# Second attention hop: another place for the score spreading, 12 filler matmuls instead of 24, and three of eight final scalings on VectorE

**Trace summary.** The page is one execution under the profiler, slowest core; times in us unless marked ns, Lnnn a source line. Parts: engine busy times, 40 slices in busy tenths (PEclk is TensorE's granted clock), DMA queues, the critical chain, the costliest instruction groups (busy, mean ns, idle before and its releaser), DMA issues. The chain is left out here.

```text
span 6924.2 us, 161536 instructions
## 1 busy us (share of the span) xinstructions
PE 6170.8 (89%) x34976; PEld 4981.0 (72%) x35081; DVE 5205.3 (75%) x17621; ACT 4249.7 (61%) x14612; POOL 3982.4 (58%) x3682
## 2 busy tenths in 40 slices
PE   5676899998789998989999888888899998999999
PEld 2222788887788787779999766666677776888887
DVE  9888788888755565247777677777677776889998
ACT  0000799997214443248888666666688887777777
POOL 6677777776736666764444444444555555444443
PEclk9555999999889999999999899999899998999999
DMA  1200676666656666667777666666677776444443
GB/s 40 6 2 2 188 198 194 196 191 206 182 165 188 196 196 193 198 192 222 222 222 222 182 201 201 198 203 184 188 218 215 214 216 185 119 125 124 128 126 118
DMA packets 1165457, 1171.57 MB, mean 169 GB/s; under 512 B 308211, under 2 KB 1039755, under 8 KB 1164574
## 3 DMA queue, kind: packets, MB, share of 16 engines
q1 hardware_dynamic: 1007326, 953.22, 44.9%
q0 software_dynamic: 158016, 217.06, 13.2%
HBM read 961.54 MB, written 392.35 MB: 196 GB/s over the span
## 5 line engine op out<-in xcount | busy, mean ns | idle before, releaser
L208 POOL DMA_INDIRECT landing_first<-messages,by_dst_meta x768 | 826.6, 1076 | 696.2 <-PE l1b_ps_b L1481 368.6
L208 POOL DMA_INDIRECT landing_last<-x,by_dst_meta x384 | 438.7, 1143 | 558.3 <-PE l_ps_a L1618 485.3
L1926 POOL DMA_INDIRECT landing_last<-x,by_src_meta x408 | 413.2, 1013 | 464.1 <-PE l2a_ps_g L2225 275.4
L1926 POOL DMA_INDIRECT landing_last<-z,by_src_meta x408 | 414.3, 1015 | 446.4 <-PE l2b_ps_g L2225 316.1
L208 POOL DMA_INDIRECT landing_first<-in_x,by_src_meta x384 | 420.4, 1095 | 118.4 <-issue 114.1
L917 ACT ACT_TABLE_LOAD x1 | 1.3, 1283 | 702.2 <-PEq L117 702.2
L1479 PE MATMUL l1b_ps_b<-root,l1b_x_t 128*128 128x256 f32 x1600 | 425.9, 389 | 0.0
L941 PE MATMUL l_ps_b<-l_w,l_both 128*128 128x256 f32 x1624 | 421.7, 382 | 0.0
L944 PE MATMUL l_ps_b<-l_w,l_agg_t 128*128 128x256 f32 x1624 | 419.7, 381 | 0.0
L1479 PE MATMUL l1a_ps_b<-root,l1a_x_t 128*128 128x256 f32 x1584 | 415.7, 385 | 3.0 <-issue 1.3
L1435 ACT ACTIVATE l1a_x_t<-l1a_ps_x,by_dst_first 128x256 f32<-128x256 f32 x400 | 168.0, 471 | 397.4 <-PE l1a_ps_x L1467 397.4
(11 more groups left out here) (391 smaller groups left out, 20292.9 us busy)
## 6 DMA issues: line engine op xcount, KB each, us to landing
l_both<-in_x_both SPq DMA_DIRECT2D x416, 256.0 KB
l2a_x<-x SPq DMA_DIRECT2D x53, 1216.0 KB
z<-l2a_result SPq DMA_DIRECT2D x400, 152.0 KB, 3.0
x<-l1b_result SPq DMA_DIRECT2D x392, 152.0 KB
l2b_x<-z SPq DMA_DIRECT2D x53, 1024.0 KB
l1b_x<-h SPq DMA_DIRECT2D x408, 128.0 KB
l1b_res<-x SPq DMA_DIRECT2D x408, 128.0 KB
l2b_res<-x SPq DMA_DIRECT2D x51, 1024.0 KB
```

The source lines that it names most:

```text
L208: pool.indirect_dma_start(gathered[:, slot, 0:D], None, source[0:count, :], bass.IndirectOffsetOnAxis(ap=rows, axis=0), bounds_check=limit ...
L1926: pool.indirect_dma_start(gathered[:, k, :], None, x_in[0:N_NODES, :], bass.IndirectOffsetOnAxis(ap=rows, axis=0), bounds_check=limit, oob ...
```

**Old kernel.**

| what | value |
|---|---|
| median of 3 runs (lowest to highest) | 6922.72 us (6919.02 to 6929.29) |
| the profiled execution | 6925.97 us, span 6924.2 us |
| TensorE, VectorE, ScalarE busy, whole span | 89%, 75%, 61% |
| second hop: `l2b_peak` reduced 52 times, first and last start | 4877.6 and 5847.6 us |
| 5000 to 5500 us: PE, DVE, ACT, POOL busy | 459.16, 387.61, 421.69, 266.88 us |
| the same stretch: granted clock, DMA share | 0.95, 0.71 |

**Task.**

```python
def agg(x):
    a_input = jnp.concatenate([x[head], x[tail]], axis=-1)
    e = jnp.sum((a_input @ fc_w.T + fc_b) * rel_e, axis=-1)
    e = jnp.where(e > 0, e, 0.2 * e)
    m = jax.ops.segment_max(e, head, num_segments=N)
    ex = jnp.exp(e - m[head])
    w = ex / jax.ops.segment_sum(ex, head, num_segments=N)[head]
    return jax.ops.segment_sum(x[tail] * w[:, None], head, num_segments=N) + x
for _ in range(2):
    x = agg(x)
    x = x / jnp.maximum(jnp.linalg.norm(x, axis=-1, keepdims=True), 1e-12)
...
x = _layernorm(x + third_layer, axis=-1)
```

**Modification.** The second hop's TensorE list puts `spread` between the halves of the sums, delays nothing else of them, issues 6+2+4 fillers in place of 16+4+4, and puts `look_up` behind both `turn_chances`. The last three of the eight final scalings of an octet (`apply`) go from ScalarE to the end of VectorE's list, with a semaphore of their own for the stores.

```diff
+APPLY_DVE = 3
...
-                        sp.wait_ge(s["out_ready"], octet.item + (q + 2))
+                        if last_hop and q >= OCT - APPLY_DVE:
+                            sp.wait_ge(s["applied"], octet.number * APPLY_DVE + (q + APPLY_DVE + 1 - OCT))
+                        elif last_hop:
+                            sp.wait_ge(s["out_ready"], octet.number * (OCT - APPLY_DVE) + (q + 2))
+                        else:
+                            sp.wait_ge(s["out_ready"], octet.item + (q + 2))
...
+                def apply(o):
+                    o.wait(dve, norm.shifted)
+                    for j, k in o.each()[OCT - APPLY_DVE:]:
+                        dve.tensor_scalar(result[:, k, :], result[:, k, :], inv2.root[:, k:k + 1], norm.bias[:, k:k + 1],
+                                          ALU.mult, ALU.add).then_inc(s["applied"], 1)
...
-                             (weigh, 1), (shift_bias, 0), (improve, 1)]
+                             (weigh, 1), (shift_bias, 0), (improve, 1), (apply, 0)]
...
-                    for j, k in o.each():
+                    for j, k in o.each()[0:OCT - APPLY_DVE]:
                         act.activation(result[:, k, :], result[:, k, :], ACT.Identity, scale=inv2.root[:, k:k + 1],
...
-                    steps = [(find_slots, 3), (find_own, 1), (part(own_rows, 0), 1), (part(aggregate, 0), 1), (part(own_rows, 1), 1)]
-                    steps += [(part(own_rows, 2), 1), (part(aggregate, 1), 1), (part(aggregate, 2), 1), (part(own_rows, 3), 1)] if not own_dve else [
-                              (part(aggregate, 1), 1), (part(aggregate, 2), 1)]
-                    steps += [(spread, 2), (part(aggregate, 3), 1), (part(fill, 16), 2), (part(turn_chances, 0), 2), (look_up, 3),
-                             (part(fill, 4), 2), (part(turn_chances, 1), 2), (part(fill, 4), 2)]
+                    steps = [(find_slots, 3), (find_own, 1), (part(own_rows, 0), 1), (part(aggregate, 0), 1), (part(own_rows, 1), 1),
+                             (part(aggregate, 1), 1), (spread, 2), (part(own_rows, 2), 1), (part(aggregate, 2), 1), (part(own_rows, 3), 1),
+                             (part(aggregate, 3), 1), (part(fill, 6), 2), (part(turn_chances, 0), 2), (part(fill, 2), 2),
+                             (part(turn_chances, 1), 2), (look_up, 3), (part(fill, 4), 2)]
```

More of the change, by code:

```diff
@@ L1815, in attention_hop @@
             "score", "e_done", "peak", "top", "wrapped", "old_top", "minus", "below", "empty", "shrunk", "chance", "p_turned", "made",
-            "agg_done", "mixed", "added", "guarded", "diag", "squared", "summed")}
+            "agg_done", "mixed", "added", "applied", "guarded", "diag", "squared", "summed")}
         s["stored"] = [ph.sem(f"stored{k}") for k in range(HOP)]
```

**After the run.** New time over old: 1.0113, so slower.

The changed kernel takes 7001.59 us (median of six runs, 6987.63 to 7010.69) where the kernel before, run again beside it, takes 6920.87 us: a ratio of 1.0113, 95% interval 1.0100 to 1.0126. It is 81 us slower. The profiled execution has a span of 7003.3 us.

The account below looks back on a forecast made before the run. The prediction took a ring of waits between VectorE and ScalarE to bound the second hop: -0.89 + 0.8 - 0.3 - 0.2 = -0.6 us an octet, over 52 octets some 30 us less, so 6893 us, range 6850 to 6928 us.

Parts of the forecast that it names:

- Fewer fillers give back 0.2 us an octet: TensorE, second hop: twelve fewer fillers free at most 4.3 us, about half by overlap; only 0.2 us an octet counted.
- the way to the other side: TensorE waits for the score, clock falls below 0.95, sums, gathers, diagonals ring longer: 0.4 us an octet, 6943 us; slower: 0.16.
- the idle time in front of the spreading: TensorE: with fewer fillers it would wait for the score in front of half its sums; spreading often waits for the score.
- The ring of waits over VectorE and ScalarE: Second hop: VectorE's bias, residual sums, mean, then ScalarE's squares, exponentials, norms, back to the bias; octet 19.05 us.
- The three scalings cost 0.8 us on VectorE and leave ScalarE standing for 2 us: Three operations ahead of VectorE's residual sums, 0.2 to 0.4 us each, about 0.8 us with wait; ScalarE idle some 2 us.
- the term, 0.8 less 0.3 us an octet: VectorE-ScalarE ring: grows 0.8 us an octet by the moved scalings, less some 0.3 us that ScalarE's own path had cost.
- Earlier spreading takes the wait for the maximum away: ScalarE, second hop: maximum and exponentials come forward, so its wait of 0.89 us an octet for the maximum should go.
- the forecast sum: Second hop, all terms: -0.89 + 0.8 - 0.3 - 0.2 = -0.6 us an octet.
- GpSimd's second four gathers wait for the later sums: GpSimd, second hop: second half of the gathers waits for later sums, a reason the filler gain was only 0.2 us.

**Why the prediction was wrong.**

**The main cause.** The kernel became 81 us slower because the twelve missing filler matmuls were what kept TensorE's clock up. Without them TensorE reached the own rows early and stood idle for 3.58 us until GpSimd's diagonals were there; the granted clock of the stage fell from 0.95 to 0.83, and the sums behind the idle time ran at 1.2 instead of 2.4 GHz, the first four matmuls 2.07 instead of 1.12 us. These sums (the steps `own_rows` and `aggregate`) lie in a ring with GpSimd (gathers, diagonals, sums, next gathers), which has no slack now. With twelve fillers put back into the changed kernel the sums' link of this ring fell from 6.73 to 4.53 us, the octet from 20.54 to 18.62 us, and the kernel to 6889.33 us, 0.36% faster than before. Taking the fillers from the kernel before and changing nothing else cost 1.26%, the whole loss. There the same cause took another path: TensorE stood 1.83 and 1.03 us in front of the exponentials and of `hot_t`, the look-up behind them took 3.45 instead of 1.86 us, and TensorE's own list became the longest.

**Fewer fillers give back 0.2 us an octet: the step that failed.** The forecast booked them as work that TensorE is rid of. Their sign is the other way round: twelve more of them at the end of the new list were worth 20.54 less 18.62, 1.92 us an octet. The forecast did name the fall of the clock and a longer ring of sums, gathers and diagonals as the way to the other side, but priced it at 0.4 us an octet, and the octet grew by 1.52 us; it also looked for the idle time in front of the spreading, where TensorE did not wait (the spreading starts at 5532.64 in the profile after, right behind the sums, which end at 5532.59). It stood ahead of the own rows, where the diagonals come from an engine whose list the change did not touch. A better price could be worked out from rows: at half clock the same matmuls take twice as long, and four groups of four matmuls, 0.86 us from start to start at full clock, lie between the diagonals and the next gather. All four at half clock would be some 3.4 us more, an estimate from above; measured were 2.20 us, as the clock came back within the third group.

The Trainium skill bears on this in "TensorE: Matmul & The Clock Gate", in the section "HAM oscillation — how this bites in real kernels": a loop in which TensorE waits long enough between bursts for the clock to fall starts each burst cold, that is at the lower clock, and pays for it in every pass. The trace agrees: 3.58 us idle, then 2.07 us for what takes 1.03 us warm, in the two turns of the ring looked at one after the other. By that rule fillers that shorten such a wait are not work to save.

**The ring of waits over VectorE and ScalarE bounds the hop: wrong.** The forecast took VectorE's bias, residual sums and mean, then ScalarE's squares, exponentials and norms, for the ring that sets the octet. With the three scalings alone on VectorE, ScalarE's squares waited 1.66 us an octet for the mean, against 7.9/42 = 0.19 us before, and the octet did not grow (18.97 against 19.02 us). TensorE was near to setting the 19.02 us: its idle times come to no more than 1.5 us of an octet (44.5 us for `hot_t`, 11.1 us ahead of the own rows and 5.7 us for the exponentials, in 42 octets). The turns shown further down point to TensorE and to its ring with GpSimd; no run was made to show it.

**The three scalings cost 0.8 us on VectorE and leave ScalarE standing for 2 us.** The operations took 1.05 us together, within the 0.2 to 0.4 us each, and ScalarE stood longer than that, 132.8/39 = 3.41 us (1.66 us with the scalings alone). But the term, 0.8 less 0.3 us an octet, is nothing in the time: the kernel with the scalings alone had the ratio 0.9997.

**Earlier spreading takes the wait for the maximum away: right only with the clock kept, and the gain did not come by that way.** That wait rose from 0.89 to 2.12 us in the changed kernel, since maximum and exponentials hang on sums and spreading that start late. With the twelve fillers back it was 15.4/42 = 0.37 us:

```profile
ACT l2b_chance L2161 <- DVE l2b_below L2078: 15.4, 42, 2.1
```

The whole octet was then 0.40 us shorter than before, where the forecast sum was 0.6 us. That the two are close is luck: the ring over VectorE and ScalarE, in which the forecast booked this wait, did not set the octet. The turns of the kernel before show where 0.40 us could be won. From one start of the diagonals to the next, 5000 to 5800 us, 18 of its 41 turns took 18.25 to 18.43 us, 17 took 19.35 to 19.40 us and six over 20 us. One long and one short turn, TensorE:

```profile
5513.50 1.51 PE L705 MATMUL l2b_ps_spare<-zero_row,ones_b 128*128 128x392 bf16 x4
5514.81 1.64 PE L2212 MATMUL l2b_ps_g<-l2b_x,l2b_diag 128*128 x4
...
5532.46 0.83 PE L705 MATMUL l2b_ps_spare<-zero_row,ones_b 128*128 128x392 bf16 x4
5533.57 1.12 PE L2212 MATMUL l2b_ps_g<-l2b_x,l2b_diag 128*128 x4 [0.28 <-issue]
```

and GpSimd:

```profile
5501.33 1.03 POOL L1926 DMA_INDIRECT landing_last<-z,by_src_meta  x1 [6.90 <-PE l2b_ps_g L2225]
...
5511.89 1.91 POOL L1962 TENSOR_TENSOR l2b_diag<-ident,l2b_guarded 128x1024 f32<-128x1024 f32 x1
5520.72 1.03 POOL L1926 DMA_INDIRECT landing_last<-z,by_src_meta  x1 [6.93 <-PE l2b_ps_g L2225]
...
5529.95 1.00 POOL L1926 DMA_INDIRECT landing_last<-z,by_src_meta  x1 [0.30 <-issue]
...
5531.27 1.92 POOL L1962 TENSOR_TENSOR l2b_diag<-ident,l2b_guarded 128x1024 f32<-128x1024 f32 x1
5538.97 1.03 POOL L1926 DMA_INDIRECT landing_last<-z,by_src_meta  x1 [5.78 <-PE l2b_ps_g L2225]
```

In the long turn (19.39 us) TensorE runs at half clock for a while and comes to the sums 1.01 us after the diagonals are done; in the short one (18.25 us) it keeps the clock and starts them 0.38 us after the diagonals. With the new order and 24 fillers 36 of 42 turns took 18.25 to 18.66 us, at a granted clock of 0.99 instead of 0.95. So at full clock both orders take nearly the same, and the 0.40 us are, by these rows, turns with a slow stretch that no longer occur. No run holds the old order at full clock throughout, so this is read from traces and not shown by an experiment.

**GpSimd's second four gathers wait for the later sums: right, and it takes back what the order gives.** In that short turn the eight gathers take 10.23 us and the sums until the next gather 5.40 us; with the new order and 24 fillers these are 10.98 and 4.53 us. One group of matmuls less lies ahead of the next gather, but the fifth gather now starts 0.81 us after the last sums end, and gathers and diagonals together are 0.8 us longer.

**What to carry to other kernels.**

Filler matmuls are not free work to be trimmed because TensorE looks busy: ask where TensorE will stand idle without them, what it does right behind that place, and whether this lies in a ring with another engine; price the half clock there by doubling the rows. An order that saves TensorE time makes it wait longer for whoever paces it, so fillers are to be tried at the new idle time: here the new order was 0.36% faster than before with 24 fillers, 16 of them there, and 1.13% slower with twelve. Other numbers and places were not tried. And before believing in a ring of waits, follow it through every engine, the quiet ones too: GpSimd was busy for half of the time, and with TensorE it made the ring that set the octet of the changed kernel.

**What the runs showed of the hardware.**

The clock fell also behind short gaps: in the old order with 12 fillers, 1.83 and 1.03 us of idle time with 0.66 us of transposes between them were followed by matmuls at half clock, while 1.63 us of idle time once an octet, in the new order with 24 fillers, left them fast (granted clock 0.99). In the kernel before, idle times of 1.07 and 1.04 us in two octets that follow each other were followed by four fillers that took 1.51 us in one and 0.83 us in the other. So the longest single gap does not tell by itself; more than that these runs do not separate.

A two-input operation of VectorE took four times as long while GpSimd made its diagonals. The timeline of the profile after:

```profile
5523.92 0.49 DVE L2104 SCALAR_TENSOR_TENSOR l2b_result<-l2b_z,l2b_inv_root,l2b_res 128x256 f32<-128x256 f32 x1
5524.21 1.97 POOL L1968 TENSOR_TENSOR l2b_diag<-ident,l2b_guarded 128x1024 f32<-128x1024 f32 x1
...
5524.35 2.10 DVE L2104 SCALAR_TENSOR_TENSOR l2b_result<-l2b_z,l2b_inv_root,l2b_res 128x256 f32<-128x256 f32 x1
```

A residual sum of 0.49 us takes 2.10 us when it starts while the diagonals are being made, and ends at 5526.45, 0.27 us after them. In the kernel before the diagonals fell on the small operations of the inverse root, whose second step took 722 ns on average against 168 ns after. The Trainium skill, "SBUF — State Buffer", section "Who interferes with whom", says that a VectorE instruction with two inputs in SBUF contends with a GpSimd instruction that reads SBUF, and the one that comes later waits; the rows agree. It was not tried whether the kernel gains without this wait.
